# Queries copied straight into diagonal blocks, self attention in pairs of batches, and four score banks at the end of the cross loop

### What does this kernel compute?

```python
x    (16, 56, 128)   ctx (16, 1500, 128)   bias (16, 1500)     # 16 heads of 8
x = x + self_attn(layernorm(x))           # softmax(q k^T / sqrt(8)) v, then proj
x = x + cross_attn(layernorm(x), ctx, bias)
    # softmax(q k^T / sqrt(8) + bias[:, None, None, :]) v, then Wo
x = x + ffn(layernorm(x))                 # top 4 of 32 SwiGLU experts + shared SwiGLU
```

### Which lines change?

`qall` is ordered by group, head, batch. It is cleared once by POOL, and each query row goes by DMA from `q1` and `q2` straight to its place on the diagonal, in pieces of 32 rows; the masked copies are gone, and ACT's queue issues part of the DMA. The constant rows come in one small copy for each head. Self attention takes two batches in each step (rows 0 to 55 and 64 to 119), and nine of the key and value projections of batches 0 and 1 are woven into its steps. The layer norm between the attentions is cut after one tile for the second time (1 and 6 tiles for 4 and 3, named by `LN_TILES`). The turned row maxima of the cross loop take one matmul for four. In the last batch, and in the second half of the one before, odd score tiles go to two further banks.

```diff
-PARTS = [((0, B // 2), (B // 2, B)), ((0, 4), (4, B // 2), (B // 2, B))]
-EARLY = 1
-OUT_STEP = 13
+PAIRS = B // 2
+PARTS = ((0, 2), (2, B))
+PREP = {1: (0, "K0"), 2: (0, "K1"), 3: (0, "K2"), 4: (0, "V0"), 5: (0, "V1"), 6: (0, "V2"),
+        7: (1, "K0"), 8: (1, "K1"), 9: (1, "K2")}
+OUT_STEP, TURN_STEP, Q_STEP = 5, 7, 8
...
+def wide(i, s):
+    return i == B - 1 or (i == B - 2 and s > KT // 2)
...
-        qall = sb("qall", [128, G, B, HG, S], F16)
+        qall = sb("qall", [128, G, HG, B, S], F16)
...
-        stb = [ps[:, 0, :], ps[:, 1, :]]
+        stb = [ps[:, n, :] for n in range(4)]
...
-        X = ((0, 512), (512, T))
+        LN_TILES = (TILES, ((0, 1), (1, TT)), TILES)
...
+        def score_bank(r, c, s, half):
+            return half + 2 * (s % 2 if wide(3 * r + c, s) else 0)
...
+        def query_rows(engine, n, k, row, part, done):
+            a, z = ((0, B),)[k] if n == 0 else PARTS[k]
+            src = (q1, q2)[part]
+            for j in range(HG):
+                engine.dma_start(qall[32 * j + row:32 * j + 32:4, :, j, a:z].rearrange("p g b q -> p g (b q)"),
+                                 src[32 * j:32 * j + 32, S * a:S * z]).then_inc(done, 16)
...
-                for row, part in ((0, 0), (1, 0), (2, 1)):
-                    sp.dma_start(qall[row::4, :, a:z].rearrange("p g b h q -> p g (b h q)"),
-                                 qd[part][:, a:z].rearrange("p b h q -> p (b h q)")).then_inc(done, 16)
...
+            def zero_queries(n):
+                memset(qall[:, 2 * n:2 * n + 2].rearrange("p g h b q -> p (g h b q)").bitcast(F32), 0.0
+                       ).then_inc(qzero_ok, 1)
...
+            def pair_times_v(k):
+                for cols in ("three", "one"):
+                    for quad in range(4):
+                        for u in range(2):
+                            rows = slice(64 * u, 64 * u + S)
+                            if cols == "three":
+                                mm(obanks[u][32 * quad:32 * quad + 27, 0:168], v[2][rows, k, 27 * quad:27 * quad + 27],
+                                   p[k][rows, 168 * quad:168 * quad + 168], start=True, stop=True, skip_group_check=True)
...
-            for j in range(3, B + 3):
-                self_step(j // 2, j % 2)
+            for s in range(PAIRS + 3):
+                self_step(s)
...
-                    pe.wait_ge(exp_done, scores_before(r, c) + 2 * s + half - 1)
+                    if wide(3 * r + c, s) and s % 2:
+                        pe.wait_ge(mx_read, 2 * ROUNDS * B)
+                    pe.wait_ge(exp_done, scores_before(r, c) + 2 * s + half - (3 if wide(3 * r + c, s) else 1))
...
-                    for j in range(HG):
-                        last = mm(misc[0:G, S * j:S * j + S], mcol[:, j::HG], fold[:], start=True, stop=True)
-                    last.then_inc(misc_done, 1)
+                    mm(misc[0:H, 0:S], mcol[:], fold[:], start=True, stop=True).then_inc(misc_done, 1)
...
-                for h in range(HG):
-                    A(qd[1][:, a:z, h, :], q2[:].rearrange("p (b q) -> p b q", b=B)[:, a:z], ACT.Copy,
-                      scale=blockmask[:, h:h + 1]).then_inc(qd_ok[k], 1)
...
-                V.tensor_tensor(qd[0][:, a:z],
-                                q1[:].rearrange("p (b o q) -> p b o q", b=B, o=1)[:, a:z].to_broadcast(shape),
-                                blockmask[:].rearrange("p (a h b) -> p a h b", a=1, b=1).to_broadcast(shape),
-                                ALU.mult).then_inc(qd_ok[k], 1)
```

More of the change, by code:

```diff
@@ L101, in uses_before @@
     i = 3 * r + c if isinstance(r, int) else c
-    n = BEFORE_LOOP + sum(used(0, j, u) for j in range(-2, i) for u in MISC)
+    n = BEFORE_LOOP + sum(used(0, j, u) for j in range(-1, i) for u in MISC)
     return n if isinstance(r, int) else n + 3 * len(MISC) * r
@@ L117, in part_of, with prep_index, self_uses, self_index @@
 def part_of(b):
-    return [a <= b < z for a, z in PARTS[1]].index(True)
-def early(r, c):
-    return isinstance(r, int) and 3 * r + c < EARLY
+    return [a <= b < z for a, z in PARTS].index(True)
+def prep_index(b, use):
+    return PREP_ORDER.index((b, use)) if (b, use) in PREP_ORDER else None
+def wide(i, s):
+    return i == B - 1 or (i == B - 2 and s > KT // 2)
 def round_of(d):
     return (1, d + 3) if d < 3 else (2, d - 3)
[L132 to L147, removed]
+def self_uses(s):
+    return [u for u, lag in (("tr", 3), ("sel", 2)) if 0 <= s - lag < PAIRS]
+def self_index(s, use):
+    return sum(len(self_uses(k)) for k in range(s)) + self_uses(s).index(use)
 def build(nc, x_d, ctx_d, bias_d, qkv_w, qkv_b, proj_w, proj_b, wq, wk, wv, wo,
@@ L298, in build @@
         mselfr_ok = sem("mselfr_ok")
-        mself_row = sem("mself_row")
+        mself_row = [sem(f"mself_row{n}") for n in range(2)]
         st_done = sem("st_done")
@@ L325, in build @@
         mcol_ok = sem("mcol_ok")
-        ctx_clear = sem("ctx_clear")
+        ctx_clear = [sem(f"ctx_clear{n}") for n in range(2)]
         ones_ok = sem("ones_ok")
-        o_clear = sem("o_clear")
-        clear_ok = sem("clear_ok")
         we_loaded = [sem(f"we_loaded{n}") for n in range(NW)]
@@ L487, in _ @@
             load_ctx(0)
+            sp.wait_ge(qconst_ok, 1)
+            sp.wait_ge(qzero_ok, 2)
+            for j in range(HG):
+                sp.dma_start(qall[32 * j + HI_ROW:32 * j + LO_ROW + 1:4, :, j].rearrange("p g b q -> p g (b q)"),
+                             qconst[0:2].rearrange("p (o x) -> p o x", o=1).to_broadcast([2, G, T])).then_inc(qfill_ok, 16)
+            sp.wait_ge(q1_ok, 2)
+            for row in range(2):
+                query_rows(sp, 0, 0, row, 0, qs_ok[0])
             load_ctx(1)
-            for half in range(2):
-                query_rows(0, half, qs_ok[half])
-                self_keys(half)
             transpose_ctx(0)
@@ L497, in _ @@
             bias_rows(1)
-            key_stacks(0)
             transpose_ctx(1)
             load_ctx(3)
+            key_stacks(0)
+            sp.wait_ge(st_done, 1)
+            sp.wait_ge(q1_ok, 3)
+            for row in range(2):
+                query_rows(sp, 1, 0, row, 0, qx_ok[0][0])
             transpose_ctx(2)
             load_ctx(4)
-            cross_queries(0)
             key_stacks(1)
-            cross_queries(1)
+            sp.wait_ge(st_done, PAIRS)
+            sp.wait_ge(q1_ok, 4)
+            for row in range(2):
+                query_rows(sp, 1, 1, row, 0, qx_ok[1][0])
+            sp.wait_ge(q2_ok, 4)
+            query_rows(sp, 1, 1, 2, 1, qx_ok[1][1])
             transpose_ctx(3)
@@ L573, in _ @@
             nc.gpsimd.tensor_copy(identh[:], ident[:]).then_inc(ident_ok, 1)
[L575 to L584, removed]
+            select(out=pick[:], in_=pick[:], compare_op=ALU.not_equal, fill=1.0, base=0,
+                   pattern=[[-9, 3], [-32, 4], [-1, 9]], channel_multiplier=1).then_inc(pick_ok, 1)
+            def zero_queries(n):
+                memset(qall[:, 2 * n:2 * n + 2].rearrange("p g h b q -> p (g h b q)").bitcast(F32), 0.0
+                       ).then_inc(qzero_ok, 1)
             def rstd_of(n, half):
                 pool.wait_ge(ln_step, 3 * (2 * n + half) + 3)
-                tiles = slice(*TILES[half])
+                tiles = slice(*LN_TILES[n][half])
                 nc.gpsimd.tensor_tensor(rstd[:, tiles], veps[:, tiles], mhalf[:, tiles], ALU.pow
@@ L712, in transpose_norm @@
             def transpose_norm(n, half, bank, done):
-                a, z = X[half]
-                pe.wait_ge(xn_ok, TT * n + z // 128)
-                for j in range(a // 128, z // 128):
-                    last = tr(ps[:, bank, 128 * j - a:128 * j - a + 128], xn[:, j], ident[:])
+                a, z = LN_TILES[n][half]
+                pe.wait_ge(xn_ok, TT * n + z)
+                out = flat_bank(bank, 128 * (z - a)) if z - a > 4 else ps[:, bank]
+                for j in range(a, z):
+                    last = tr(out[:, 128 * (j - a):128 * (j - a) + 128], xn[:, j], ident[:])
                 last.then_inc(done, 1)
@@ L725, in out_project, with wait_for_bank @@
             def out_project(n, half, out, done):
-                a, z = X[half]
-                for j in range(a // 128, z // 128):
-                    last = mm(out[:, 128 * j - a:128 * j - a + 128], attn[:, 128 * j:128 * j + 128],
+                a, z = LN_TILES[n + 1][half]
+                for j in range(a, z):
+                    last = mm(out[:, 128 * (j - a):128 * (j - a) + 128], attn[:, 128 * j:128 * j + 128],
                               wt32[:, n], start=True, stop=True)
                 last.then_inc(done, 1)
+            def wait_for_bank(r, c, use):
+                k = prep_index(3 * r + c, use)
+                if k is None:
+                    pe.wait_ge(misc_read, batch_index(r, c, use))
+                elif k:
+                    pe.wait_ge(prep_read, k)
+                else:
+                    pe.wait_ge(mselfr_ok, 2)
             def key_project(r, c, j, part=None):
```

(119 more changed lines are left out.)

472 lines of the change are left out of this document (220 added, 252 removed).

### What does the profiler show before the change?

The page is one execution under the profiler, slowest core; times in us unless marked ns, Lnnn a source line. Parts: engine busy times, 40 slices in busy tenths (PEclk is TensorE's granted clock), DMA queues, the critical chain, the costliest instruction groups (busy, mean ns, idle before and its releaser), DMA issues.

```text
span 530.6 us, 16284 instructions
## 1 busy us (share of the span) xinstructions
PE 455.5 (86%) x6841; PEld 297.1 (56%) x6841; DVE 377.0 (71%) x603; ACT 345.5 (65%) x716; POOL 261.1 (49%) x207
## 2 busy tenths in 40 slices
PE   3225898568999999999999999999989886799995
PEld 2013676234677677667677667667766653344442
DVE  6752445878777777777777777777778234899994
ACT  6802654424788788788788888888876772355552
POOL 4399005458668568558657756751400310145430
PEclk9757889865999999999999999999999997899998
DMA  6991069183768674794694695483202020011101
GB/s 129 226 260 56 3 129 209 53 236 110 128 205 204 124 165 143 123 194 124 114 208 125 125 186 107 115 94 97 89 12 61 13 51 1 16 45 46 30 1 35
DMA packets 79758, 58.24 MB, mean 110 GB/s; under 512 B 62350, under 2 KB 69830, under 8 KB 79686
## 3 DMA queue, kind: packets, MB, share of 16 engines
q1 hardware_dynamic: 78886, 57.15, 48.3%
q0 software_dynamic: 512, 0.03, 0.1%
q10 hardware_dynamic: 288, 0.03, 0.0%
HBM read 17.01 MB, written 0.46 MB: 33 GB/s over the span
## 4 chain that ended last, share of the span: by engine, by line
PE 61%; DVE 12%; issue 10%; ACT 5%; POOL 2%; DVEq 0%; POOLq 0%; ACTq 0%
PE ps L925 18%; PE ps L814 12%; PE ps L903 6%; DVE mx L1514 3%; PE ps L817 3%; DVE v L1609 3%; ACT v L1269 3%; PE ps L368 3%; PE ps L370 3%; PE ps L369 3%; PE ps L824 2%; PE ps L744 2%; PE ps L747 2%; PE ps L745 2%; PE ps L962 1%
## 5 line engine op out<-in xcount | busy, mean ns | idle before, releaser
L1514 DVE TENSOR_REDUCE mx<-ps 120x2 f32<-120x1000 f32 x192 | 221.1, 1195 | 66.8 <-PE ps L903 66.7
L1209 ACT ACTIVATE p<-ps 125x448 f32<-125x448 f32 x288 | 140.6, 543 | 9.0 <-PE ps L925 7.5
L925 PE MATMUL ps<-qall,ks 128*125 128x224 f16 x768 | 134.4, 278 | 6.0 <-ACT p L1209 2.8
L925 PEld LDWEIGHTS ps<-qall,ks 128*125 128x125 f16 x768 | 75.7, 137 | 46.4 <-ACT p L1209 23.1
L620 POOL TENSOR_TENSOR k<-k,zero 128x500 f16<-128x500 f32 x45 | 45.9, 1021 | 92.8 <-ACT k L1145 92.8
L814 PE MATMUL ps<-p,v 125*27 125x168 f32 x1280 | 72.8, 312 | 0.0
L600 POOL TENSOR_TENSOR ch<-ctx,zero 128x1536 f16<-128x1536 f32 x16 | 44.0, 2748 | 41.5 <-issue 27.8
L624 POOL TENSOR_TENSOR k<-k 128x500 f16<-128x500 f32 x45 | 51.1, 1135 | 3.5
L610 POOL TENSOR_TENSOR ch<-ctx,ch 128x1536 f16<-128x1536 f32 x16 | 51.4, 3212 | 1.3
L1209 ACT ACTIVATE wnat<-ps 125x448 f32<-125x448 f32 x96 | 47.0, 541 | 7.5 <-PE ps L925 7.5
L903 PE MATMUL ps<-ks,qall 31*56 31x500 f16 x768 | 44.8, 407 | 6.7 <-DVE mx L1514 6.6
(11 more groups left out here) (178 smaller groups left out, 811.6 us busy)
## 6 DMA issues: line engine op xcount, KB each, us to landing
ks<-k SPq DMA_DIRECT2D x48, 375.0 KB
ctx<-in_ctx SPq DMA_DIRECT2D x16, 672.0 KB
ks<-in_L_ffn_W SPq DMA_DIRECT2D x48, 64.0 KB, 2.0
qall<-late SPq DMA_DIRECT2D x6, 448.0 KB, 6.9
ks<-brow SPq DMA_DIRECT2D x32, 46.9 KB
qall<-qd SPq DMA_DIRECT2D x3, 448.0 KB, 8.5
ctx<-in_ctx SPq DMA_DIRECT2D x16, 78.0 KB
qall<-qconst SPq DMA_DIRECT2D x1, 896.0 KB, 10.3
```

The source lines that it names most:

```text
L925: last = mm(stb[half][0:KP, 224 * (g % 2):224 * (g % 2) + 224], ks[c % 3][:, g, KP * s:KP * s + KP], qall[:, g, 3 * r + c].rearrange("p h ...
L1209: A(p[s % 4][0:KP, 448 * half:448 * half + 448], stb[half][0:KP, 0:448], ACT.Exp, scale=SCALE).then_inc(exp_done, 1)
L1514: V.tensor_reduce(mx[:, h:h + 2, k // 2], mxb[0:120, 2 * pair:2 * pair + 2, 0:CH], axis=AX.X, op=ALU.max).then_inc(mx_read, 1)
```

### How long did it take before?

| what | value |
| --- | --- |
| median of three runs | 533.33 us (532.56 to 533.93) |
| profiled execution, its time and its span | 532.37 us, span 530.6 us |
| busy: PE, DVE, ACT, POOL | 455.5, 377.0, 345.5, 261.1 us |
| first score of the self loop (L836) | at 52.84 us |
| second half of the output projection of self attention (L729) | at 95.89 us |
| 200 to 400 us (cross loop): busy PE, DVE, ACT | 198.59, 152.53, 161.68 us |
| DMA into `qall` from `qconst`, from `late` and from `qd` | 1 of 896 KB; 6 and 3 of 448 KB (10.3, 6.9 and 8.5 us from issue to landing) |

### What was predicted before the run?

The front was taken as a chain of waits, the cross loop as full on PE (198.59 of 200 us). Sum: 533.3 - 23 (front) - 5 (row maxima) - 2 (last batch) = 503 us, range 492 to 515 us.

### What happened to the run time?

The kernel now needs 4.0% less time.

The changed kernel takes 511.8 us (median of four runs, 511.28 to 511.98) beside 532.98 us for the kernel before on the same chip: a ratio of 0.9599, 95% interval 0.9582 to 0.9615, or 21.2 us less.

What follows compares the result with a forecast made beforehand.

Steps and rivals of the forecast that it cites:

- 23 us up to the first cross exponential: Front, both attentions' preparation and self loop: first cross exponential at about 107 us instead of 130.40 us, 23 us earlier.
- 5 us for the row maxima: Cross loop: one matmul instead of four turns the maxima, saving about 0.4 us of PE in each of 16 batches.
- 2 us for the last batch: Last cross batch, where neither PE nor ACT is full: four score banks let them overlap better, 2 us less.
- the start of the self scores: Front: all rounds of the row maxima start at about 27 us and run without the gap.
- this term: Front: self loop starts at about 38 us instead of 52.84 us, 15 us less, with the turning of maxima hidden.
- the stretch between the attentions: Behind the self loop: second masked copy, 2.33 us on the path, goes, and cross keys of batch 1 are ready.
- The self loop: Pair step of about 3.7 us instead of 4.2 us a pair; loop gains perhaps 4 us with its drain.
- The two small terms: Cross loop: 5 us from turning the row maxima by one matmul, and 2 us from four banks in the last batch.
- The way to a slower kernel: Pair step 1.5 us more, each cross batch 2 us more from strided query rows: about 540 us; chance of slower 0.03.

### Why was the prediction right, and where its sum was off?

The prediction was 503 us, with 492 to 515 us as its range, as a sum of 23 us up to the first cross exponential, 5 us for the row maxima and 2 us for the last batch. The kernel went from 532.98 to 511.8 us. The direction and the range held; 21.2 us came in place of 30.

**The cause of the gain.** Three things make it up. Up to the end of cross batch 0 the change gains 12.1 us (152.56 to 140.49 us). The row maxima turned by one matmul in place of four gain 0.3 us in each later batch up to 14, 4.1 us together: iterations of 19.04 us in place of 19.34 us, and with the four matmuls put back alone they took 19.34 us again and the kernel 516.28 us. The four score banks gain 5.0 us in the last two batches: with two banks put back alone batch 15 took 14.96 us again in place of 10.78 us, and the kernel 518.38 us.

**What carries the front's gain.** The 12.1 us are a balance: the self loop starts 9.4 us earlier (43.46 in place of 52.84 us), takes 5.8 us less (37.3 in place of 43.1 us up to the second half of the output projection), the stretch up to the first cross exponential takes 4.3 us more, and 1.2 us are gained behind it. The earlier start does not come from the row maxima, which end 2.1 us later than before. It comes from what stood between them and the loop: there PE made six projections of batch 0 for 6.5 us, which are now woven into the steps of the loop, and then sat idle until 52.84 us for a constant of the experts that POOL finished at 52.59 us, while all else was ready at 49.03 us. By this reading some 3.6 us of the gain come from moving that wait; it was not put back alone. In the loop a pair step takes mostly 3.15 us, with a projection in it, where two batches took 4.20 us. With the six projections made one behind another in one step, each waited for its copy, the loop took 45.9 us in place of 37.3 us and the kernel about 522 us, 11 us more, in part at a lower clock. So the weaving is shown to carry the largest part; the pairing was not undone alone, and its share is read from the step times only.

**The first step that failed: the start of the self scores.** The prediction had the rounds of the row maxima start at about 27 us, because most bytes of the query copies go away. They started at 32.17 us, later than the 30.68 us before. Fewer bytes did not help, for two reasons. The query blocks are now cleared by POOL while VectorE normalises, and the seven tiles took 5.69 us in place of 1.89 us; with POOL's clearing held back until they were done they took 1.88 us, the scores came at 29.56 us and the kernel took 508.97 us. And the scores wait for the last of seven copies in ScalarE's queue, which lands about 7 us after its issue; with the keys issued ahead of the queries they only waited for the queries, until 33.30 us. The loop started 5.5 us later than the 38 us that the sum had. That the rest of this term came out is luck: 11.3 us lie between the first scores and the loop, as the 11 us forecast, but the turning of the maxima, forecast as hidden, held PE for 2.76 us between the two halves, and the wait for POOL's constant, which was part of the 52.84 us, was not in the forecast's account.

**The second step that failed: the stretch between the attentions.** The sum took 15 us for the loop's start, 4 us for the loop and so left 4 us to be gained in the time from the second half of the output projection to the first cross exponential, since masked copies of 2.33 us leave the chain. This time grew from 34.4 us (95.89 to 130.30) to 38.7 us (80.71 to 119.39), 8.3 us off, the largest single piece of what was missing from the 23 us. The new cut of the layer norm leaves six tiles in this stretch in place of three, and VectorE's work on them is on the chain: 2.9 us more until their normalising starts (output projection, adding, statistics), 3.1 us more for normalising them, 6.29 in place of 3.22 us, both beside POOL's splitting; behind that only 1.7 us were gained. With POOL made to wait for the normalising, six tiles took 1.62 us, the stretch 34.7 us and the kernel 506.65 us. So 3.9 of the 8.3 us are this meeting of VectorE and POOL. For the rest no run was made; the chain has 13.5 us of VectorE's row maxima of the first cross batches there, 13.4 us before, which the change does not touch.

The Trainium skill, "SBUF — State Buffer", section "SBUF: two separate sides", states that the pair of ports that VectorE, in a two-port mode, shares with GpSimd (POOL) is an exclusive lock: who starts first holds it for a whole instruction, and the other blocks. The two traces agree in the times: one tile of 128 by 128 takes 0.27 us alone, up to 3.19 us beside a POOL memset of 3.15 us and up to 3.25 us beside a POOL split of 3.09 us. In which mode VectorE ran, no run shows.

**The self loop.** A pair step was forecast at 3.7 us and took 3.15 us, and the loop gained 5.8 us in place of 4; against it stands a stall of 2.7 us in its ninth step, where ScalarE issues four query copies ahead of the evacuation that PE waits for.

**The two small terms.** For the maxima 5 us were forecast and 4.1 us came. For the last batch 2 us were forecast and 5.0 us came in the last two batches, 5.8 us where the clock did not fall. ACT had been busy 10.77 of the 14.96 us of batch 15, so it was idle for 4.19 us, and was then busy 10.02 of 10.78 us; the batch became 4.18 us shorter. Its whole idle time could have been counted. The way to a slower kernel, a pair step of 1.5 us more and strided query rows that cost each cross batch 2 us, did not appear: with four matmuls for the maxima the iterations take 19.34 us in the old order and in the new. Its price of 540 us was also too low for its own terms: eight pair steps and sixteen batches add 44 us to what is left of the forecast's gains, which gives some 550 us.

### What carries over to other kernels?

When work moves to an idle engine, look at what the neighbour does at that moment: POOL was busy 53% of the span, and yet its clearing and its splitting each stretched a VectorE normalising on the chain of waits, by 3.8 and 4.7 us. A wait that keeps them apart brought the cross loop 2.0 and 3.9 us forward, and the kernels took 2.8 and 5.2 us less. Look also at what a loop waits for before its first turn: a constant that only the last part needs held PE for some 3.6 us here. Serial work with a copy between two engines, some 1.5 us a piece at the full clock, is worth weaving into a loop that already runs as a chain. And where a loop's last turn has lost the work that fills it, count the idle time of the engine that the other waits for: further banks gave back nearly all of ACT's 4.19 us. PE's busy time is the poorer guide there; for the same 241 matmuls it fell from 12.53 to 10.63 us.

### What did the runs show of the hardware that was not expected?

- A VectorE `tensor_scalar` from SBUF to SBUF in f32 nearly stops beside POOL: 0.27 us a tile alone (1.89 us for seven), 5.69 us for seven beside two POOL memsets of 3.15 and 1.41 us, which only write, and 6.29 us for six beside two POOL splits of 2.75 and 3.09 us.
- A small f32 matmul costs by its count and hardly by its stationary columns: the records for the row maxima have a median of 213 ns with 4 columns and 214 ns with 16, and one in place of four saved 0.3 us in each iteration.
- PE reads query rows in four separate runs of 56 elements as fast as 224 in one piece: the score matmuls have a mean of 275 ns after and 278 ns before.
- The granted clock fell in different places in kernels that differ little, and moved what was measured there. With the six projections made at once, PE was busy 1.90 of the 4.1 us from 49.5 to 53.6 us, and then the clock was at its lower level, 1.2 GHz, from 53.6 to 63.8 us; woven into the loop, from 57.7 to 72 us, PE was busy 13.55 of 14.3 us and had the full clock, 2.4 GHz. In the changed kernel's profile it was at the lower level from 394.3 to 397.7 us, inside cross batch 14, and the batch took 18.42 us; with the full clock throughout it took 17.62 us.
